# Four graph layers: the opening, two gaps and the perceptron remade, and the issuing of transfers moved between engines in the attention passes

## The chip, the cores and the metric

The kernel runs on one core of a Trainium2 chip. The metric is device time in microseconds (us) of one launch. The engines are called TensorE (PE in the rows; PEld is its weight load), VectorE (DVE), ScalarE (ACT), GpSimd (POOL) and SyncE (SP). A "q" behind the name of an engine (SPq) marks work of its queue, as the issue of a DMA.

## What is computed

A graph of 6250 nodes with 256 features and 106,250 edges (sorted by destination, self loops among them) goes through four layers. Each is added to its input and normalised.

```python
def gat(x, W, att_src, att_dst, bias):              # 4 heads of 64
    h = x @ W
    alpha = leaky_relu(a_src[src] + a_dst[dst])      # a = (h * att).sum(-1), per head
    e = exp(alpha - segment_max(alpha, dst)[dst])
    return segment_sum(e / segment_sum(e, dst)[dst] * h[src], dst) + bias
def gin(h):
    z = (1 + eps) * h + segment_sum(h[src], dst)
    z = relu(z @ W1 + b1) @ W2 + b2
    return relu(layernorm(z + h) * gamma + beta)
def relations(h, weight):                            # 16 relation matrices
    return segment_sum(einsum('ni,rio->rno', h, weight)[edge_type, src] * edge_weight, dst)

x = layernorm(x + gat(x, ...L0))
x = layernorm(x + gin(x))
x = layernorm(x + gat(relu(gat(x, ...L2a)), ...L2b))
x = layernorm(x + relations(x, W3))
```

## The kernel before

**Tiling.** The edges lie in 831 tiles of 128. A tile is summed into blocks of 128 nodes by a matrix product with a one-hot matrix; where a tile reaches into a second block it is taken twice, so there are 879 steps. Fifteen steps are a batch (`K = 15`), there are 59 batches (the last has 9 steps), and gathered rows lie in three slots of a batch each (`SLOTS = 3`). The nodes are 49 blocks in seven groups of seven (`GROUP = 7`).

**Stages.** They run one after the other, and each ends with a barrier of all engines (`graph_layers`, L2070): `lay_out_and_project` (index tables and the first projection), `aggregate_attention` a0, `finish_first`, `aggregate` a1, `perceptron`, `aggregate_attention` a2, `finish_second`, `aggregate_attention` a3, `finish_third` (the relation products), `aggregate` a4, `last_norm`. Three of them are attention passes: the first (a0), the second (a2) and the third (a3).

**Opening.** VectorE computes index columns. For eight tables TensorE turns seven squares of 128 each (L309) through two PSUM buffers and ScalarE copies each square (L373), 56 copies, with a projected block of the first layer in between. Gates follow: TensorE L320, VectorE copies L505, and casts L515. Then VectorE adds the bias to x for each of seven groups (L524) and splits the scores (L702 to L706). The projected rows are stored by SyncE (L623).

**An attention pass.** GpSimd gathers a tile's rows with one indirect DMA each (L867), into the slot that the batch before the last but one has left. VectorE writes, in the first pass only, the "turned" table of a batch (L1037) from a broadcast of places (L888); SyncE stores it (keep, L906), and the later passes load it again (L894) in place of computing it. TensorE makes the node scores (L927), VectorE reduces them (L1042), joins them with the rows' scores (L1049), and after a segmented maximum ScalarE takes the exponential (L979) and weighs the rows (L984, 60 instructions a batch in `weigh`). TensorE sums (L954) against one-hots that VectorE makes (L996), and VectorE adds the sums up (L1015). VectorE works a batch's head for the next batch among the tiles of this one. In all passes SyncE issues places or the turned table (480 KB), the marks of segments (L901) and keep, each behind a semaphore:

```python
                for q in range(BATCHES):
                    load(q, q // SLOTS, q % SLOTS)
```

In the second and third pass SyncE also fetches one tile in each of the batches 8, 16, ... 56 (`TAKEN`), 16 rows in each batch, of 1 KB each (`RowFetch`: `indices` L725, `bring` L738, `put` L745), into one of two holding buffers, and puts the tile into its slot when it is free; GpSimd leaves that gather out. ScalarE's loop over batches is a hardware loop over three slots (`all_batches`).

**finish_first.** For each group GpSimd multiplies a node's own row (L1416), VectorE averages (L1437, L1438), adds to x (L1541), takes the statistics and factors (L550 to L566), ScalarE scales (L574), TensorE turns and multiplies by W1 (L1497), ScalarE copies the turned blocks (L1517) and VectorE the products (L1534).

**The first aggregate** begins with seven additions of VectorE over all groups (L1350), ahead of its loop.

**The perceptron** is a pipeline in ticks of one group. In tick t VectorE, for group t, adds z to the kept x (L1894, `evacuate`), for t−1 takes statistics (L550), multiplies by gamma (L1898), adds beta (L1901) and adds to x (L1905), takes the statistics of the second norm for t−2, and makes the kept copy of t+1 (L1886). ScalarE applies both norms for a whole group at once (L574), and from t = 3 on TensorE projects the blocks of group t−3 for the next layer. There are 7 + 3 ticks.

**finish_second.** VectorE prepares the next weights (L679 to L691), then averages the groups.

## Time and profile before

| what | value |
|---|---|
| runs | 6744.8, 6751.52, 6764.16 us, median 6751.52 |
| the profiled execution | 6746.06 us, its span 6744.3 us |
| granted TensorE clock, mean | 0.793 |
| busy share: TensorE, VectorE, ScalarE, GpSimd | 69%, 64%, 47%, 61% |
| DMA | 891.78 MB, mean 132 GB/s |

The rows below are from this one execution. Times are us from the start of the span unless marked ns. In a row of windows each engine has its busy time with the number of instructions, then the granted TensorE clock, the mean busy share of the 16 DMA engines, and GB/s. In a timeline a row is start, duration, engine, line, operation, result <- operands; a bracket is idle time of the engine just before, and what ended it; rows of equal instructions in succession are drawn together (xN), with the duration from the first start to the last end.

### The profile page before, as it was taken

Reading aid. Unit: us, or ns where it says so; the run is one execution under the profiler, and the core shown is the slowest. Engines: PE = TensorE matmul, PEld = TensorE weight load, DVE = VectorE, ACT = ScalarE, POOL = GpSimd, SP = SyncE. Lnnn points to the kernel's source line nnn. Section 1 sums busy time; section 2 is a strip of 40 time slices with the busy share of each in tenths; the row PEclk is TensorE's granted clock in tenths of the full one; section 3 lists DMA queues with packets and bytes.
Section 4 is the critical chain, followed back from the end, with each engine's and each line's share of the span. In section 5 each row is a group of like instructions: output and inputs, shape, how many; then the busy total and the mean of one; then the engine's idle time right before and its main releaser. Section 6 shows DMA issues by size and latency. Waiting matters only on the chain. (4 is left out here: it accounts for less than half of the span.)

```text
span 6744.3 us, 115386 instructions
## 1 busy us (share of the span) xinstructions
PE 4684.8 (69%) x15413; PEld 3010.4 (45%) x15413; DVE 4348.5 (64%) x15043; ACT 3136.4 (47%) x12043; POOL 4090.9 (61%) x4303
## 2 busy tenths in 40 slices
PE   5777777555655566777777677777789998555554
PEld 4444444343434344444444444444544444334433
DVE  4888888855555566887877777788871001555555
ACT  3777777510000015888888577787853332000000
POOL 2777777347777732777777277777720002777776
PEclk8777777778787877777777777777789999877787
DMA  5555555333333322544545444554544444333334
GB/s 164 158 164 164 162 163 163 114 92 112 111 111 112 111 62 75 140 140 140 140 140 140 132 137 139 140 142 138 140 150 161 162 152 138 110 112 111 111 111 122
DMA packets 459776, 891.78 MB, mean 132 GB/s; under 512 B 96962, under 2 KB 292494, under 8 KB 459182
## 3 DMA queue, kind: packets, MB, share of 16 engines
q0 software_dynamic: 204336, 574.37, 30.9%
q1 hardware_dynamic: 239233, 300.19, 13.6%
q10 hardware_dynamic: 15628, 11.14, 0.6%
q8 instruction: 165, 2.70, 0.2%
q14 instruction: 414, 3.38, 0.2%
HBM read 710.63 MB, written 168.96 MB: 130 GB/s over the span
## 5 line engine op out<-in xcount | busy, mean ns | idle before, releaser
L867 POOL DMA_INDIRECT sb_a_rows<-gat_rows,sb_src_rows x2623 | 2499.5, 953 | 1217.6 <-issue 1201.9
L984 ACT ACTIVATE sb_a_rows<-sb_a_rows,sb_a_ex 128x65 f32<-128x65 f32 x10548 | 2547.0, 335 | 5.7
L954 PE MATMUL ps_a_psum<-sb_a_rows,sb_a_onehot 128*128 128x268 f32 x5274 | 2011.3, 529 | 408.4 <-DVE sb_a_onehot L996 241.7
L1309 PE MATMUL ps_a_psum<-sb_a_rows,sb_a_onehot 128*128 x3516 | 1175.5, 491 | 883.0 <-ACTq L1294 564.4
L954 PEld LDWEIGHTS ps_a_psum<-sb_a_rows,sb_a_onehot 128*128 128x128 f32 x5274 | 1230.9, 255 | 941.5 <-DVE sb_a_onehot L996 671.5
L1309 PEld LDWEIGHTS ps_a_psum<-sb_a_rows,sb_a_onehot 128*128 128x128 f32 x3516 | 808.9, 243 | 1250.0 <-issue 1118.5
L1253 POOL DMA_INDIRECT sb_a_rows<-relation_rows,sb_tile_rows x810 | 767.9, 948 | 980.6 <-POOLq L2070 733.0
L1015 DVE TENSOR_TENSOR sb_sums<-sb_sums,ps_a_psum 128x268 f32 x2460 | 1053.6, 428 | 36.4 <-PE ps_a_psum L954 22.3
L1253 POOL DMA_INDIRECT sb_a_rows<-node_rows,sb_tile_rows x810 | 773.1, 954 | 309.0 <-issue 278.3
L996 DVE TENSOR_SCALAR sb_a_onehot<-sb_iota_f,sb_place 128x128 f32<-128x128 f32 x2637 | 811.3, 308 | 48.3 <-issue 47.1
L1680 PE MATMUL ps_rel_py<-sb_rel_w,sb_rel_xt 128*128 128x512 f32 x1568 | 683.4, 594 | 0.5 <-ACT sb_rel_xt L1688 0.5
L927 PE MATMUL ps_a_pnode<-sb_scores,sb_a_turned 128*128 x2655 | 351.1, 193 | 426.5 <-issue 368.0
L1323 DVE TENSOR_SCALAR sb_a_onehot<-sb_iota_f,sb_place,sb_edge_w 128x128 f32<-128x128 f32 x879 | 332.5, 379 | 361.5 <-POOLq L1246 183.8
L1337 DVE TENSOR_TENSOR sb_sums<-sb_sums,ps_a_psum 128x256 f32 x879 | 370.7, 422 | 268.8 <-PE ps_a_psum L1309 254.9
L1337 DVE TENSOR_TENSOR sb_x<-sb_x,ps_a_psum 128x256 f32 x879 | 370.6, 422 | 250.8 <-PE ps_a_psum L1309 241.7
L927 PEld LDWEIGHTS ps_a_pnode<-sb_scores,sb_a_turned 128*128 128x128 bf16 x2655 | 265.9, 101 | 587.7 <-issue 520.2
L1850 ACT ACTIVATE sb_mlp_ht<-ps_mlp_pt 128x256 f32<-128x256 f32 x49 | 18.2, 384 | 1056.0 <-PE ps_mlp_pt L1813 1054.8
L560 ACT ACTIVATE sb_end_std<-sb_end_std 128x7 f32<-128x7 f32 x7 | 1.5, 209 | 1039.8 <-DVE sb_end_std L555 1039.8
L1680 PEld LDWEIGHTS ps_rel_py<-sb_rel_w,sb_rel_xt 128*128 128x128 f32 x1568 | 295.5, 191 | 353.3 <-issue 352.4
L1697 ACT ACTIVATE sb_rel_out<-ps_rel_py 128x512 f32<-128x512 f32 x392 | 234.0, 597 | 438.8 <-PE ps_rel_py L1680 438.8
L979 ACT ACTIVATE sb_a_ex<-sb_a_alpha 128x124 f32<-128x124 f32 x177 | 54.3, 307 | 778.2 <-DVE sb_a_alpha L1127 778.2
L1319 DVE TENSOR_SCALAR sb_a_onehot<-sb_iota_f,sb_place 128x128 f32<-128x128 f32 x879 | 273.8, 312 | 183.6 <-issue 99.9
(207 smaller groups left out, 3412.9 us busy)
## 6 DMA issues: line engine op xcount, KB each, us to landing
relation_rows<-sb_rel_out SPq DMA_DIRECT2D x98, 1024.0 KB, 4.4
sb_a_turned<-edge_to_node SPq DMA_DIRECT2D x118, 480.0 KB
sb_a_rows<-gat_rows,sb_src_rows POOLq DMA_INDIRECT x2623
sb_a_sp_held<-gat_rows SPq DMA_DIRECT2D x1792, 1.0 KB
sb_a_places<-places_in_block SPq DMA_DIRECT2D x59, 480.0 KB
edge_to_node<-sb_a_turned SPq DMA_DIRECT2D x59, 480.0 KB
sb_a_sp_held<-node_rows SPq DMA_DIRECT2D x1664, 1.0 KB
sb_a_sp_held<-relation_rows SPq DMA_DIRECT2D x1664, 1.0 KB
```

What stands on the lines that cost most here:

```text
L867: pool.indirect_dma_start(out=G[:, q % SLOTS, k, :], out_offset=None, in_=g.table, in_offset=bass.IndirectOffsetOnAxis(ap=g.rows[:, q * K ...
L927: last = nc.tensor.matmul(p_node[:, k * 6 * HEADS:(k + 1) * 6 * HEADS], turned01[:, k * P:(k + 1) * P], g.scores[:, bass.ds(blk[k], 1), :, ...
L954: nc.tensor.matmul(p_sum[:, k % OHS, 0:ROW], onehot[:, k % OHS, :], G[:, b, k, :], start=True, stop=True).then_inc(summed, 1)
L984: last = act.activation(part, part, ACT.Copy, scale=ex[:, b, k * HEADS + h:k * HEADS + h + 1])
L996: dve.tensor_scalar(onehot[:, k % OHS, :], g.iota_f[:, :], g.place[:, bass.ds(s, 1)], None, ALU.is_equal)\
L1015: dve.tensor_tensor(acc, acc, p_sum[:, k % OHS, 0:ROW], ALU.add)\
L1253: pool.indirect_dma_start(out=G[:, t % HOLD, :], out_offset=None, in_=table, in_offset=bass.IndirectOffsetOnAxis(ap=rows[:, t:t + 1], axis ...
L1309: nc.tensor.matmul(p_sum[:, k % OHS, 0:DIM], onehot[:, k % OHS, :], flat(G[:, bass.ds(slot[k], 1), :]), start=True, stop=True).then_inc(su ...
L1319: dve.tensor_scalar(onehot[:, k % OHS, :], g.iota_f[:, :], g.place[:, bass.ds(s, 1)], None, ALU.is_equal)\
L1323: dve.tensor_scalar(onehot[:, k % OHS, :], g.iota_f[:, :], g.place[:, bass.ds(s, 1)], weights[:, bass.ds(s, 1)], ALU.is_equal, ALU.mult).t ...
L1337: dve.tensor_tensor(acc, acc, p_sum[:, k % OHS, 0:DIM], ALU.add)\
L1680: last = self.nc.tensor.matmul(self.p_y[:, n % self.BANKS, :], self.xT[:, j % 2, f * P:(f + 1) * P], self.w3[:, f, n * self.PAIR:(n + 1) * ...
```

## The change

Opening: a table is turned in two parts of four and three squares and copied by two instructions of 512 and 373 columns; `prepare` of the projection runs ahead of the wait for `bdone`; bias additions of groups 0 to 2 run before the gates, of group 3 inside their loop, of 4 to 6 after them. Attention: SyncE fetches a tile in each of the batches 4, 8, ... 56, 14 in all, and now in the first pass too; it has one holding buffer and fetches 128 rows straight, then waits until the slot is free and puts the tile. ScalarE issues keep, places or turned table, and marks for the next batch ahead of weighing a batch, in a program written out for all batches. `fwd` and `diag`, and `seg`, `t1` and `t2` share memory. `finish_first`: eight parts, of which the first two have two and five blocks, and ScalarE in place of VectorE copies the products. First aggregate: the beginning additions run group by group in the loop, whose first four batches are written out. `finish_second`: its own rows are loaded ahead of the weights, and `prepare` runs after the first average. Perceptron: three kept buffers, eleven ticks (`LAG = 4`), statistics of the first norm and both scalings block by block, gamma and beta on GpSimd.

```diff
--- before.py
+++ after.py
...
-TAKEN = range(8, BATCHES - 1, 8)
+TAKEN = range(4, BATCHES - 1, 4)
...
-    TURNS = 2
+    PARTS = ((0, 4), (4, CHUNKS))
...
-                    for c in range(CHUNKS):
-                        n = a * CHUNKS + c
-                        if n >= TURNS:
-                            pe.wait_ge(saved, n - TURNS + 1)
-                        nc.tensor.transpose(p_tr[:, n % TURNS, 0:P], arr[:, a, c, :], g.ident[:, :])\
-                            .then_inc(turned, 1)
+                    for i, (c0, c1) in enumerate(PARTS):
+                        if a:
+                            pe.wait_ge(saved, (a - 1) * 2 + i + 1)
+                        for c in range(c0, c1):
+                            last = nc.tensor.transpose(p_tr[:, i, (c - c0) * P:(c - c0 + 1) * P],
+                                                       arr[:, a, c, :], g.ident[:, :])
+                        last.then_inc(turned, 1)
...
-                    for c in range(CHUNKS):
-                        z = min((c + 1) * P, TILES if a >= 6 else STEPP)
-                        n = a * CHUNKS + c
-                        act.wait_ge(turned, n + 1)
-                        act.activation(OUTS[a][:, c * P:z], p_tr[:, n % TURNS, 0:z - c * P],
+                    for i, (c0, c1) in enumerate(PARTS):
+                        z = min(c1 * P, TILES if a >= 6 else STEPP)
+                        act.wait_ge(turned, 2 * a + i + 1)
+                        act.activation(OUTS[a][:, c0 * P:z], p_tr[:, i, 0:z - c0 * P],
...
+                pr.prepare(dve)
                 dve.wait_ge(bdone, 1)
...
+                def add_bias(c):
+                    dve.wait_ge(pr.turned, (c + 1) * GROUP)
+                    dve.tensor_tensor(g.X[:, group_of(c), :], g.X[:, group_of(c), :],
+                                      bias_sb[:, :].unsqueeze(1).to_broadcast([P, GROUP, DIM]),
+                                      ALU.add).then_inc(biased, 1)
+
+                dve.wait_ge(bias_in, 16)
+                for c in range(3):
+                    add_bias(c)
                 diagonals(0)
                 for c in range(CHUNKS):
                     z = min((c + 1) * P, STEPP)
+                    if c == 4:
+                        add_bias(3)
...
-                dve.wait_ge(bias_in, 16)
-                for c in range(GROUPS):
-                    dve.wait_ge(pr.turned, (c + 1) * GROUP)
-                    dve.tensor_tensor(g.X[:, group_of(c), :], g.X[:, group_of(c), :],
-                                      bias_sb[:, :].unsqueeze(1).to_broadcast([P, GROUP, DIM]),
-                                      ALU.add).then_inc(biased, 1)
+                for c in range(4, GROUPS):
+                    add_bias(c)
                 pr.split(dve)
...
+    def stats_one(self, dve, w, b, y):
+        w.inc(dve.bn_stats(self.stats[:, b, :], y(b)))
+
+    def spread_end(self, dve, w, a, z):
+
+        w.settle(dve)
+        for b in range(a, z):
+            w.inc(dve.bn_aggr(self.mv[:, b, :], self.stats[:, b, :]))
+        w.settle(dve)
+        dve.tensor_scalar(self.std[:, a:z], self.mv[:, a:z, 1], LN_EPS, None, ALU.add)\
+            .then_inc(self.var_ok, 1)
+
+    def apply_one(self, act, n, b, y):
+
+        act.wait_ge(self.coef_ok, n + 1)
+        act.activation(y(b), y(b), ACT.Identity, scale=self.inv[:, b:b + 1],
+                       bias=self.shift[:, b:b + 1]).then_inc(self.applied, 1)
...
-        fwd = sb.sb(f"{tag}_fwd", [KH, P], FP32)
-        seg = sb.sb(f"{tag}_seg", [KH, P], FP32)
-        diag = sb.sb(f"{tag}_diag", [KH, 2, KH], FP32)
+        fwd_all = sb.sb(f"{tag}_fwd", [P, P], FP32)
+        seg_all = sb.sb(f"{tag}_seg", [P, P], FP32)
+        fwd, seg = fwd_all[0:KH, :], seg_all[0:KH, :]
+        diag = fwd_all[0:KH, 0:2 * KH].rearrange("p (a e) -> p a e", a=2)
         last_max = sb.sb(f"{tag}_last_max", [P, HEADS, HK], FP32)
         so_far = sb.sb(f"{tag}_so_far", [P, HEADS, HK], FP32)
         first_max = sb.sb(f"{tag}_first_max", [P, HEADS, HK], FP32)
         final = sb.sb(f"{tag}_final", [P, HEADS, HK], FP32)
-        t1 = sb.sb(f"{tag}_t1", [P, K, HEADS], FP32)
-        t2 = sb.sb(f"{tag}_t2", [P, K, HEADS], FP32)
+        t1 = seg_all[:, 0:KH].rearrange("p (k h) -> p k h", k=K)
+        t2 = seg_all[:, KH:2 * KH].rearrange("p (k h) -> p k h", k=K)
...
-        taken = () if first else TAKEN
-        if not first:
-            by_sp = RowFetch(nc, sem, sb, f"{tag}_sp", ENG.SP, g.rows, g.table, ROW, 2)
+        by_sp = RowFetch(nc, sem, sb, f"{tag}_sp", ENG.SP, g.rows, g.table, ROW, 1)
...
-                for q in range(BATCHES):
-                    load(q, q // SLOTS, q % SLOTS)
+                for i, q in enumerate(TAKEN):
+                    by_sp.indices(sp, i, q * K + K - 1)
+                    if i:
+                        by_sp.wait_put(sp, i - 1)
+                    by_sp.bring(sp, i, 0, P)
+                    sp.wait_ge(summed, q * K + K)
+                    by_sp.put(sp, i, G[:, q % SLOTS, K - 1, :])
...
+                def keep(q):
+
+                    act.wait_ge(t01_ok, q + 2)
+                    act.dma_start(flat(g.turned01[q * P:(q + 1) * P, :, :]), turned01[:, :])\
+                        .then_inc(t01_kept, 16)
+
+                def load(q):
+
+                    if first:
+                        act.wait_ge(t01_ok, q + 1)
+                        act.dma_start(places[:, :], g.places[q * K:(q + 1) * K, :]
+                                      .rearrange("k e -> (k e)").partition_broadcast(P))\
+                            .then_inc(places_in, 16)
+                    else:
+                        act.wait_ge(node_ok, q + 1)
+                        act.dma_start(turned01[:, :], flat(g.turned01[q * P:(q + 1) * P, :, :]))\
+                            .then_inc(t01_in, 16)
+                    act.wait_ge(diag_ok, q + 1)
+                    act.dma_start(marks[:, :], g.marks[q * K:(q + 1) * K, :, :]
+                                  .rearrange("k h e -> (k h) e")).then_inc(marks_in, 16)
+
                 def weigh(q, i, b):
                     act.wait_ge(dif_ok, q + 1)
                     act.activation(ex[:, b, :], A[:, 0:TOP], ACT.Exp).then_inc(ex_ok, 1)
@@ -985,7 +998,13 @@
                                                   scale=ex[:, b, k * HEADS + h:k * HEADS + h + 1])
                         last.then_inc(weighted, 1)
 
-                all_batches(act, weigh)
+                load(0)
+                for q in range(BATCHES):
+                    if first:
+                        keep(q)
+                    if q + 1 < BATCHES:
+                        load(q + 1)
+                    weigh(q, q // SLOTS, q % SLOTS)
...
+                def begin(c):
+
+                    own = into[:, group_of(c), 0:DIM]
+                    dve.scalar_tensor_tensor(
+                        out=own, in0=own, scalar=one_eps[:, 0:1],
+                        in1=bias[:, :].unsqueeze(1).to_broadcast([P, GROUP, DIM]),
+                        op0=ALU.mult, op1=ALU.add).then_inc(begun, 1)
...
+                        if b1 is not None and isinstance(s, int) and s < BLOCKS:
+
+                            if s % GROUP == GROUP - 3 and s // GROUP + 1 < GROUPS:
+                                begin(s // GROUP + 1)
+                            if s % GROUP == 0:
+                                dve.wait_ge(begun, 2 + s // GROUP)
...
+                    begin(0)
+                for q in range(4):
+                    turn(q, q // SLOTS, q % SLOTS)
...
-        cuts = [(c * GROUP, (c + 1) * GROUP) for c in range(GROUPS)]
+        cuts = [(0, 2), (2, GROUP)] + [(c * GROUP, (c + 1) * GROUP) for c in range(1, GROUPS)]
...
+                        if n >= 2:
+                            evacuate(n - 2)
+
+                def evacuate(n):
...
+                    act.wait_ge(mult, n + 1)
+                    act.activation(g.sums[:, n, 0:DIM], p_y[:, n % TS, 0:DIM], ACT.Copy)\
+                        .then_inc(evac, 1)
...
+                at.load(sp, 0)
                 pr.load_weights(sp)
-                at.load(sp, 0)
...
+                    if c == 0:
+                        pr.prepare(dve)
...
+    NR = 3
+    LAG = 4
...
+            @block.gpsimd
+            def _(pool):
+                pool.wait_ge(vecs_in, 16 * 3)
+                for n in range(BLOCKS + 1):
+                    if n < BLOCKS:
+                        pool.wait_ge(ln1.applied, n + 1)
+                        pool.tensor_tensor(r(n), r(n), vec[:, 1, :], ALU.mult).then_inc(scaled, 1)
+                    if n:
+                        pool.wait_ge(scaled, n)
+                        pool.tensor_tensor(r(n - 1), r(n - 1), vec[:, 2, :], ALU.add)\
+                            .then_inc(shifted, 1)
...
+                        if k and there(t - 1):
+                            ln1.apply_one(act, t - 1, (t - 1) * GROUP + k - 1, r)
+                        if k and there(t - 3):
+                            ln2.apply_one(act, t - 3, (t - 3) * GROUP + k - 1, x)
...
+                    if there(t - 3):
+                        ln2.factors(dve, w, t - 3, *span(t - 3))
+                    if there(t):
+                        dve.wait_ge(kept, t + 1)
                     for k in range(GROUP):
-                        if layer:
-                            evacuate(t, k)
-                        if k == 0 and one:
-                            dve.wait_ge(evac, t * GROUP)
-                            ln1.spread(dve, w, *span(t - 1), r)
-                        if k == 2 and one:
+                        n = t * GROUP + k
+                        if there(t):
+                            evacuate(n)
+                            if k:
+                                dve.wait_ge(evac, n)
+                                ln1.stats_one(dve, w, n - 1, r)
+                        if k == 0 and there(t - 1):
                             ln1.factors(dve, w, t - 1, *span(t - 1))
-                        if k == 3 and two:
+                        if k == 2 and there(t - 2):
+                            add(t - 2)
+                        if k == 3 and there(t + 1):
+                            keep(t + 1)
+                        if k == 4 and there(t - 2):
                             dve.wait_ge(used, t - 1)
                             ln2.spread(dve, w, *span(t - 2), x)
-                        if k == 5 and one:
-                            with_gamma(t - 1)
-                        if k == 5 and two:
-                            ln2.factors(dve, w, t - 2, *span(t - 2))
-                        if k == 6 and one:
-                            with_beta(t - 1)
-                            add(t - 1)
-                    if t + 1 < GROUPS:
-                        if t:
-                            dve.wait_ge(used, t)
-                        keep(t + 1)
+                    if there(t):
+                        dve.wait_ge(evac, (t + 1) * GROUP)
+                        ln1.stats_one(dve, w, (t + 1) * GROUP - 1, r)
+                        ln1.spread_end(dve, w, *span(t))
```

## Rows read from the trace of the kernel before

**Rows 1.** Windows: first attention pass, gap, perceptron, second attention pass; busy by engine.

```profile
127.70:1276.90 1149.20, 816.44 (x2879) 534.58 (x2879) 922.94 (x3532) 867.15 (x3575) 840.98 (x879) 0.74 0.54 158
1276.90:1411.60 134.70, 67.09 (x294) 54.65 (x294) 92.77 (x199) 45.08 (x106) 22.44 (x7) 0.74 0.31 100
2438.00:2648.60 210.60, 137.93 (x588) 109.45 (x588) 129.37 (x337) 101.96 (x309) 0.01 (x1) 0.84 0.12 38
2648.60:3773.90 1125.30, 820.23 (x2879) 537.77 (x2879) 890.99 (x3473) 890.49 (x3594) 828.99 (x872) 0.75 0.49 137
```

**Rows 2.** Groups of instructions, 2750 to 3700 us: count, busy, mean ns, idle before.

```profile
L867 POOL DMA_INDIRECT sb_a_rows<-gat_rows,sb_src_rows x757 | 719.7, 951 | 230.7 <-issue 229.4 <-PE ps_a_psum L954 1.2
```

**Rows 3.** Waits, 2750 to 3700 us: total, times, longest.

```profile
DVE sb_a_sm L1049 <- DMA sb_a_rows<-gat_rows,sb_src_rows: 43.8, 29, 5.2
```

**Rows 4.** Waits, 300 to 1200 us, first attention pass.

```profile
ACT sb_a_ex L979 <- DVE sb_a_alpha L1127: 197.7, 47, 5.6
...
POOL sb_a_rows L867 <- PE ps_a_psum L954: 9.4, 20, 2.4
...
DVE sb_a_sm L1049 <- DMA sb_a_rows<-gat_rows,sb_src_rows: 0.6, 1, 0.6
```

**Rows 5.** Source line L373: duration min/median/max ns, first and last start.

```profile
L373 ACT ACTIVATE sb_src_rows<-ps_w_p_tr x7: 269/277/298, 54.9 to 57.0; 128x128 uint32<-128x128 f32 x6, 128x117 uint32<-128x117 f32 x1
```

**Rows 6.** Timeline, VectorE, 83 to 109 us: start, us, [idle before].

```profile
83.45 0.42 DVE L505 COPY sb_sums<-ps_w_p_tr 128x256 f32<-128x256 f32 x1 [19.48 <-PE ps_w_p_tr L320]
...
108.49 13.65 DVE L524 TENSOR_TENSOR sb_x<-sb_x,sb_p_bias 128x1792 f32<-128x1792 f32 x7
```

**Rows 7.** Source line L1697: a 512-column copy on ScalarE.

```profile
L1697 ACT ACTIVATE sb_rel_out<-ps_rel_py x392: 597/597/598, 4997.1 to 5679.3; 128x512 f32<-128x512 f32 x196
```

**Rows 8.** Timeline, first attention pass, 734 to 772 us.

```profile
734.82 0.81 DVE L1037 TENSOR_SCALAR sb_a_turned<-sb_a_places,sb_iota_p 128x1920 bf16<-128x1920 bf16 x1
734.88 10.40 ACT L984 ACTIVATE sb_a_rows<-sb_a_rows,sb_a_ex 128x65 f32<-128x65 f32 x43
...
735.66 0.33 SPq L906 DMA_DIRECT2D edge_to_node<-sb_a_turned  x1
...
750.29 14.49 ACT L984 ACTIVATE sb_a_rows<-sb_a_rows,sb_a_ex 128x65 f32<-128x65 f32 x60
...
754.36 0.71 DVE L1037 TENSOR_SCALAR sb_a_turned<-sb_a_places,sb_iota_p 128x1920 bf16<-128x1920 bf16 x1
...
771.25 0.72 DVE L1037 TENSOR_SCALAR sb_a_turned<-sb_a_places,sb_iota_p 128x1920 bf16<-128x1920 bf16 x1
```

**Rows 9.** Busy time by window of 1 us, first attention pass.

```profile
742.00:743.00 1.00, 1.00 (x4) 0.69 (x3) 0.43 (x2) 1.00 (x5) 0.69 (x2) 0.50 0.53 159
```

**Rows 10.** Groups of instructions, 1276 to 1412 us.

```profile
L1534 DVE COPY sb_sums<-ps_f_py 128x256 f32<-128x256 f32 x49 | 19.4, 421 | 25.6 <-PE ps_f_py L1497 25.6
```

**Rows 11.** Timeline, gap after the first attention pass.

```profile
1282.39 6.38 POOL L1416 TENSOR_TENSOR sb_f_t<-sb_f_own_rows,sb_f_self_w 128x1792 f32<-128x1792 f32 x2 [40.60 <-DMA sb_f_own_rows<-gat_rows]
...
1285.74 4.91 DVE L1437 TENSOR_TENSOR sb_f_t<-sb_f_t,sb_sums 128x1792 f32<-128x1792 f32 x1 [5.50 <-POOL sb_f_t L1416]
...
1383.75 0.17 DVE L566 SCALAR_TENSOR_TENSOR sb_f_shift<-sb_f_mv,sb_f_inv 128x7 f32<-128x7 f32 x1
```

**Rows 12.** Source line L1886: duration min/median/max ns, first and last start.

```profile
L1886 DVE TENSOR_TENSOR sb_mlp_r<-sb_x,sb_mlp_vec x7: 2018/2026/2029, 2445.1 to 2576.8; 128x1792 f32<-128x1792 f32 x7
```

**Rows 13.** Timeline, perceptron, TensorE at the start of a tick.

```profile
2552.74 0.44 PE L1813 MATMUL ps_mlp_pt<-sb_ident,sb_sums 128*128 128x128 f32 x2 [3.97 <-ACT sb_x L574]
```

**Rows 14.** Timeline of SyncE: rows of a tile; indices and first row.

```profile
1430.17 39.80 SPq L738 DMA_DIRECT2D sb_a_sp_held<-node_rows  x76
...
2804.39 0.49 SPq L725 DMA_DIRECT2D sb_a_sp_idx<-sb_src_rows  x1
2808.07 1.11 SPq L738 DMA_DIRECT2D sb_a_sp_held<-gat_rows  x3
```

**Rows 15.** Timeline, gap before the third attention pass.

```profile
3780.63 0.50 DVE L685 COPY sb_p_wx<-sb_p_w 128x256 f32<-128x256 f32 x2 [3.07 <-DMA sb_p_att<-L_gnn_att_dst]
```

181 lines of the change are left out of this document (64 added, 117 removed).

## The prediction

> **What bounds the kernel now.** I cut the span into its stages (busy time by window) and asked in each which engine never rests. An attention pass lasts about as long as GpSimd takes to issue its gathers: 872 of them in the 1125.3 us of the second [rows 1]. The instruction is 0.951 us long and the next one comes 230.7/757 = 0.305 us later, 1.255 us apiece, nearly all of the rest being its own issue [rows 2]. VectorE there stood 43.8 us of 950 waiting for gathered rows [rows 3]: GpSimd sets the pace in the second pass, and the third looks like it. The first attention pass is the exception: in 900 us VectorE waited once for rows, 0.6 us, and GpSimd 9.4 us for slots [rows 4]. VectorE's chain through a batch sets the end, and GpSimd keeps up with it. Between passes GpSimd is idle, so each gap is paid in full: 127.7 us ahead of the first pass, 134.7 us after it, 210.6 us of perceptron [rows 1]. A result within 0.3%, some 20 us, can't be told from no change.
>
> **Opening, −15.5 us.** Eight tables are turned by 56 small copies, the first at 54.9 us [rows 5]; VectorE's wait for them ends at 83.45 [rows 6]: (83.45−54.9)/8 = 3.57 us a table, one projected block of some 1.1 us in between. Now two wide copies replace seven. A 512-column copy is 0.60 us [rows 7], the 373-column one I put at 0.5; 1.1 and the block make 2.2 to 2.3, so 1.3 us are saved eight times: 10.3. VectorE stands idle for 19.5 us before the gates; four of the seven bias additions of 1.95 us (13.65 in all, after the gates now [rows 6]) move into that wait or between gates: 7.8 more off its path. The stores of the projection follow ScalarE, which gets only part of the 10.3 (its last ones wait for its own later blocks), and their landing would then come some 3 us behind VectorE. So 15.5 in place of 18. Bounds −11 and −17.
>
> **First attention pass, +7 us.** GpSimd loses 14 gathers, 17.5 us, but isn't the bound, so they count nothing. What matters is who issues the transfers. SyncE issues keep (480 KB out) at 735.66, right after the turned table of 734.82 is made [rows 8], and places (480 KB in) behind it. ScalarE will issue both before it weighs batch q, so after it ended batch q−1: 734.88+10.40 = 745.28. The table is next written at 754.36. I put the pair's landing at 6.4 us after keep's issue: in the seventh microsecond the DMA share is 0.53 at 159 GB/s [rows 9], the mean of the pass being 0.54 and 158 [rows 1], so only gathers are left. 9.1 us are there for 6.4: nearly 3 over. But the batches are uneven. The next table follows 19.5 us after the last in one and 16.9 (771.25−754.36) in the other; in a short one, one in four, ScalarE ends at 750.29+14.49 = 764.78 and 6.5 us are left, nothing over. I take 0.5 us on 15 short batches: 7. ScalarE's own 1.1 us of issuing goes into its wait for VectorE, 197.7 us over 47 batches, 4.2 each [rows 4], so free; without that cover it would be 1.1 × 59 = 65. Bounds 0, and +30 (2 us on each short batch).
>
> **Gap after the first pass, −25 us.** VectorE is busy 92.8 of 134.7 us [rows 1]. 49 evacuations of 0.42 us (20.6) and their 25.6 us of waits for TensorE [rows 10] leave it: 46. The last factors are at 1383.75 [rows 11], and the 21.5 us behind them are two groups of evacuation, a tail that stays, because ScalarE's scaling, TensorE's two products and the copy still follow the last group. 46−21.5 = 25. ScalarE, busy 45 us, takes 49 × 0.4 more between its copies. The first part is two blocks now, where two GpSimd multiplications of 3.2 us came first and VectorE's took 4.91 instead of 2.02 beside one [rows 11, 12]. Bounds −17, if ScalarE's copies stretch the tail, and −29, if the first part gives its wait back.
>
> **First aggregate, 0.** Seven begin additions of 2 us go into the loop; the same gathers follow.
>
> **Perceptron, −42 us.** The keep steps, one a tick, go from 2445.1 to 2576.8, six ticks of 22 us [rows 12]; the full ones among them are longer, 24. VectorE is busy 129.4/7 = 18.5 us a group [rows 1]. The multiplication by gamma and the addition of beta, as large as the keep step's 2.02, go to GpSimd: 14.4 are left. TensorE has 137.9 us at a granted clock of 0.84 [rows 1], at full clock 116, or 16.5 a tick, and each full tick it also stands 3.97 us until ScalarE has scaled a group in a row [rows 13]; both scalings come block by block now. I put the ticks at 15.6, 10, 15.5, 15.5, then 19 three times (two layers at once, TensorE's 16.5 not quite packed), then 12.3, 9.5, 9.5, 9.3, one tick more than before: 154.5 us from 2445.1, where the stage now ends its last evacuation some 197 after that. Bounds: 22 in the three full ticks and 8 more in the others, −25; all ticks at the sum of their busiest engine, −57. GpSimd's 1792 columns took 3.2 us [rows 11], so 98 steps of 0.46, 6.4 a tick, are no bound.
>
> **Second and third attention passes, −8.8 us each.** Fourteen tiles instead of seven leave GpSimd: 7 × 1.255 [rows 2]. VectorE had 43.8 us to give in 950 [rows 3]. SyncE fetches a tile row by row: 76 rows took 39.8 us, so 128 take 67.0; the indices 3.7 (2808.07−2804.39) [rows 14], the put 0.5, in all 71 to 73. Four batches of 59 gathers take 59 × 1.255 = 74.0. It fits with 1 to 3 us over. What is queued behind SyncE's wait for a free slot is only its next tile. ScalarE's transfer of 480 KB is one instead of two; at half of 6.4 us it hides in the same room. Bounds 0 and −9.
>
> **Gap before the third attention, −2.** VectorE waits 3.07 us for a weight before its first scaling [rows 15]; its own rows come first now. Bounds 0, −3.
>
> **Sum:** −15.5+7−25−42−8.8−8.8−2 = −95. The profiled execution took 6746.1 us (span 6744.3); the median of runs is 6751.5, 5.4 above. 6746.1−95 = 6651; as a median 6657.
>
> **Rivals.** (A) ScalarE's transfers land late; this one ends slower. Place: VectorE's wait before it writes the turned table. If the pair takes x us more than I put it at (behind 128 row transfers of SyncE and the gathers), 44 long batches lose x−3 and 15 short ones x. At x = 5: 88+75 = 163, against 102 saved elsewhere: 6807, as a median 6813. It makes the kernel slower at all from x = 4 or so. For: the room shrinks from 18 us to 9.1 and 6.5. Against: the transfers and their engines are the same. 7%.
> (B) SyncE becomes the pace: a cycle of 76 us or more, and every fourth batch waits for its put. The 17.6 are lost: 6675. For: 1 to 3 us are all the room [rows 14]. 12%.
> (C) The gaps give less: −11, −17 and −30 for the perceptron, 24 us short: 6681. For: the ticks are my schedule, and VectorE's step took 4.91 us beside a GpSimd multiplication [rows 11]. If GpSimd's 45 us (98 × 0.46) stop each keep and add they meet, 28 of VectorE's 150 us, that is 8 us. 14%.
> The Trainium skill ("SBUF — State Buffer", section "SBUF: two separate sides") says that a VectorE step with two SBUF inputs and a GpSimd step that reads SBUF hold their shared port pair as an exclusive lock, which speaks against moving gamma and beta; by it the 8 us are lost whole. Rows 11 agree with it.
> (D) The first pass gains too, half of its 17.5, because GpSimd's 9.4 us of waits [rows 4] show how little slack there is, and no transfer is late: 16 us more, 6641. 12%.
> (E) The change doesn't do what it says: the steps that come block by block leave full ticks at 24, so of the perceptron nothing is gained: 6699. 5%.
> As summed: 50%.
>
> The range takes in B with C, and D with the lower bounds of two gaps: 6620 to 6710. Faster by over 0.3% (below 6731) are all cases but A and some mixtures near it: 0.90; same 0.04; slower 0.06.
>
> **What would show each step.** First gather near 112 us. Then the first pass: few waits of VectorE with a transfer as releaser, under 10 us in all, where A wants over 100; 1149 us long by the windows now, 1156 expected. 865 gathers in each pass, 1.255 apart in the later two; VectorE's wait for rows a little down from 43.8; a stop for SyncE's put at every fourth batch would be B. The gap after the first pass near 110. The perceptron near 168, keep steps in its full ticks 19 us apart. I am wrong if the first pass takes over 1170, if the perceptron stays above 186, or if the later passes don't shorten.

## The result and the profile after

The changed kernel takes 6643.85 us (median, 6639.58 to 6648.45, 4 runs) where the kernel before took 6752.19 in its runs: ratio 0.9838, 95% interval 0.9821 to 0.9855, 108 us less. The prediction was 6657, a range of 6620 to 6710. The profiled execution took 6645.55 us, its span 6643.7. The sum came out near by luck: one of its terms, the first attention pass, has the wrong sign.

I set the two spans against each other by the starts of GpSimd's first and last gather of each pass (L867 before, L891 after, L1253 and L1272 in the aggregates):

| stretch | before | after | change | forecast |
|---|---|---|---|---|
| opening, to the first gather | 127.8 | 115.2 | −12.6 | −15.5 |
| first attention pass | 1113.1 | 1096.5 | −16.6 | +7 |
| gap behind it | 170.8 | 148.0 | −22.8 | −25 |
| first aggregate | 1019.7 | 1025.0 | +5.3 | 0 |
| gap with the perceptron | 217.2 | 181.9 | −35.3 | −42 |
| second attention pass | 1093.4 | 1087.9 | −5.5 | −8.8 |
| gap | 116.2 | 112.5 | −3.7 | −2 |
| third attention pass | 1094.0 | 1085.0 | −9.0 | −8.8 |

They add up to −100.2; the spans differ by 100.6. Each figure is from one execution before and one after; where the same stage ran unchanged in the kernels of the experiments, its spread is given below. In the same order as [rows 1], the busy time by window of the changed kernel, with the third pass added (length, engines, clock, DMA share, GB/s):

```profile
115.20:1247.00 1131.80, 830.89 (x2879) 536.42 (x2879) 930.70 (x3538) 868.62 (x3576) 834.06 (x865) 0.74 0.56 163
1247.00:1359.70 112.70, 65.96 (x294) 53.38 (x294) 75.44 (x151) 57.40 (x155) 23.10 (x8) 0.78 0.36 118
2391.00:2566.60 175.60, 128.01 (x588) 102.45 (x588) 105.70 (x323) 98.97 (x308) 87.43 (x99) 0.88 0.14 46
2566.60:3691.70 1125.10, 822.33 (x2883) 532.72 (x2883) 893.09 (x3486) 868.51 (x3576) 825.48 (x865) 0.75 0.50 139
3767.00:4883.00 1116.00, 824.00 (x2879) 533.87 (x2879) 893.17 (x3474) 867.28 (x3576) 822.63 (x865) 0.75 0.50 139
```

865 gathers in each attention pass, VectorE's work in the gap down from 92.8 to 75.4 us, ScalarE's up from 45 to 57, and 87 us of GpSimd in the perceptron. In the first pass GpSimd waits for nothing but its own issue now, which the waits between 300 and 1200 us show (total, times, longest):

```profile
ACT sb_a_ex L992 <- DVE sb_a_alpha L1146: 187.5, 48, 4.9
...
PE ps_a_pnode L919 <- issue: 79.0, 36, 3.4
...
DVE sb_a_sm L1068 <- DMA sb_a_rows<-gat_rows,sb_src_rows: 13.8, 16, 2.8
...
POOL sb_a_rows L891 <- PE ps_a_psum L946: 0.3, 1, 0.3
```

Against [rows 4] GpSimd's waits for a slot are gone (0.3 for 9.4 us), and VectorE waits 13.8 us for rows where it waited 0.6. TensorE's idle time by "issue" ahead of the node scores was 117.2 us in the same window before. What that issue is shows in TensorE's queue: a register load of the batch's 15 block numbers stands there (L832 before, L856 after; count, then min/median/max ns). Before the change:

```profile
L832 PEldq TENSOR_LOAD <-sb_block_of x47: 1574/4512/4936, 314.3 to 1192.1; - x47
```

and after it:

```profile
L856 PEldq TENSOR_LOAD <-sb_block_of x49: 1574/3577/4062, 299.1 to 1198.4; - x49
```

3.58 us in place of 4.51 in the median. The shortest, 1.57, stand in every fourth batch in both, and in the kernel before those are the short batches (16.9 us for 19.5 in [rows 8], about what the load is shorter). In the second pass of the kernel before, where no turned table is stored, the median is 3.57.

How ScalarE issues its transfers, in a timeline of the first pass (start, us):

```profile
697.83 2.73 ACT L997 ACTIVATE sb_a_rows<-sb_a_rows,sb_a_ex 128x65 f32<-128x65 f32 x11
...
700.36 0.33 ACTq L972 DMA_DIRECT2D edge_to_node<-sb_a_turned  x1
...
700.46 0.57 ACT L997 ACTIVATE sb_a_rows<-sb_a_rows,sb_a_ex 128x65 f32<-128x65 f32 x2
...
700.94 0.82 ACT L997 ACTIVATE sb_a_rows<-sb_a_rows,sb_a_ex 128x65 f32<-128x65 f32 x3
...
701.66 1.53 ACT L997 ACTIVATE sb_a_rows<-sb_a_rows,sb_a_ex 128x65 f32<-128x65 f32 x6
...
711.74 0.72 DVE L1056 TENSOR_SCALAR sb_a_turned<-sb_a_places,sb_iota_p 128x1920 bf16<-128x1920 bf16 x1
...
719.26 0.33 ACTq L972 DMA_DIRECT2D edge_to_node<-sb_a_turned  x1
...
730.77 0.71 DVE L1056 TENSOR_SCALAR sb_a_turned<-sb_a_places,sb_iota_p 128x1920 bf16<-128x1920 bf16 x1
```

The keep of 700.36 is issued while eleven weighings that stand ahead of it in the program (two, three and six after it) are still to be carried out, up to 703.2: the queue of ScalarE runs 2.8 us ahead of its engine, and by the same eleven in every batch but the first. From there to the next table it is 11.4 us, and 11.5 from the next keep. Over all 58 batches the room is 9.12 us at the least and 11.6 in the median, and no table waited.

SyncE in the second pass, a put, the indices, the rows and the next put:

```profile
2709.20 0.51 SPq L770 DMA_DIRECT2D sb_a_rows<-sb_a_sp_held  x1
2709.76 0.59 SPq L750 DMA_DIRECT2D sb_a_sp_idx<-sb_src_rows  x1
2713.77 65.95 SPq L763 DMA_DIRECT2D sb_a_sp_held<-gat_rows  x128
2783.07 0.49 SPq L770 DMA_DIRECT2D sb_a_rows<-sb_a_sp_held  x1
```

128 rows take 65.95 us. The put comes 3.35 us after the last row, some 1.5 of that for landing, and the cycle is 73.9 us: GpSimd's pace for four batches sets it, with about 2 us over. VectorE's waits for rows in that pass, 2670 to 3600 us:

```profile
DVE sb_a_sm L1068 <- DMA sb_a_rows<-gat_rows,sb_src_rows: 53.3, 48, 2.5
```

They rose, from 43.8 us in 950 [rows 3] to 53.3 in 930, where the prediction had them a little down. The pass is still GpSimd's: 864 steps from gather to gather in 1087.9 us are 1.259 us each.

### The profile page after: what moved, and what is told of

Same layout as the page of the kernel before. It is cut to its first block and busy times, and to the rows that moved or that the text cites. A ratio compares the mean times of both kernels' runs of the same rounds, so it can differ in the third digit from the quotient of the medians.

```text
span 6643.7 us, 126219 instructions
## 1 busy us (share of the span) xinstructions
PE 4686.9 (71%) x15413; PEld 2994.8 (45%) x15413; DVE 4313.4 (65%) x14986; ACT 3120.3 (47%) x12035; POOL 4164.6 (63%) x4374
## 5 line engine op out<-in xcount | busy, mean ns | idle before, releaser
L891 POOL DMA_INDIRECT sb_a_rows<-gat_rows,sb_src_rows x2595 | 2482.2, 957 | 1000.0 <-issue 998.2
L1272 POOL DMA_INDIRECT sb_a_rows<-relation_rows,sb_tile_rows x810 | 767.7, 948 | 980.5 <-issue 951.8
L1272 POOL DMA_INDIRECT sb_a_rows<-node_rows,sb_tile_rows x810 | 776.1, 958 | 301.2 <-issue 215.2
```

Source lines behind the costliest of these rows:

```text
L891: pool.indirect_dma_start(out=G[:, q % SLOTS, k, :], out_offset=None, in_=g.table, in_offset=bass.IndirectOffsetOnAxis(ap=g.rows[:, q * K ...
L1272: pool.indirect_dma_start(out=G[:, t % HOLD, :], out_offset=None, in_=table, in_offset=bass.IndirectOffsetOnAxis(ap=rows[:, t:t + 1], axis ...
```

## The experiments

Each is an edit of the changed kernel, timed against the kernel before. "Pass" is from the first to the last gather's start. T is the theory that transfers issued early stretch TensorE's register load and so make VectorE's chain the bound of the pass, where with late ones GpSimd is. R is that GpSimd's gathers set the pace all along and it does not matter who issues the transfers, or when.

**SyncE issues in the first pass, GpSimd gathers all of it.**

```diff
+        taken = range(0) if first else TAKEN
...
+                if first:
+                    for q in range(BATCHES):
+                        load_and_keep(q)
...
-                    if first:
-                        keep(q)
-                    if q + 1 < BATCHES:
+                    if not first and q + 1 < BATCHES:
                         load(q + 1)
```

> The changed kernel with the first attention pass put back: SyncE issues keep, places and marks in it, GpSimd gathers all 879 tiles. Theory T (SyncE's transfers right behind the turned table hold up TensorE's and VectorE's next instructions, and that is what made the pass chain-bound) and rival R (GpSimd's gathers were the pace of this pass all along, the issuer is of no account) both expect the pass to go from 1096.5 us between its first and last gather back to about 1113, and the kernel to be 16 to 17 us over the changed one, about 6660. It fixes the size of what the other three have to explain.

Pass 1115.8 us (1113.1 in the kernel before), 6662.26 us, ratio 0.9867 (0.9851 to 0.9883). The register load's median is 4.5 us again. The two changes of the pass together are worth 19.

**The same, with 7 tiles fetched by SyncE.**

```diff
-        taken = range(0) if first else TAKEN
+        taken = range(8, BATCHES - 1, 8) if first else TAKEN
```

> As the run before it, but SyncE also fetches 7 tiles in the first pass, 16 rows in each batch between its transfers, so GpSimd gathers 872. T: the chain still sets the pace, the pass stays at 1110 to 1114 us. R: it loses 7 gathers of 1.269 us and takes about 1104. TensorE's idle time by issue ahead of the node scores between 300 and 1200 us: about 117 us in both.

Pass 1102.7, so 13.1 shorter for 7 gathers of 1.27 (8.9); ratio 0.9853 (0.9837 to 0.987). By the two forecasts this speaks for R and against T, and even R gives too little. But the run didn't hold the chain where it was, as both forecasts had it. Behind its row transfers SyncE issued places 10.0 us after the table in the median, where it was 1.1 in the run before; keep stayed at 0.74. The load shrank, TensorE's issue came to 101.0 us, not to 117 (121.1 in the run before), and VectorE's wait for the node scores to 72.2 from 85.5:

```profile
L858 PEldq TENSOR_LOAD <-sb_block_of x47: 1572/4308/4805, 314.0 to 1186.4; - x47
```

```profile
PE ps_a_pnode L951 <- issue: 101.0, 33, 4.0
...
DVE sb_a_node_scores L1092 <- PE ps_a_pnode L951: 72.2, 34, 2.4
```

So VectorE's chain itself was shorter, by 13.3 us of this wait in 900, about what the pass lost, and the run can't tell T from R. In its median batch places starts only after the load has ended, so keep alone stretched the load to 4.31 us, most of the way.

**ScalarE issues, GpSimd gathers all 879 tiles of the first pass.**

```diff
+        taken = range(0) if first else TAKEN
...
-                for i, q in enumerate(TAKEN):
+                for i, q in enumerate(taken):
```

> The changed kernel, but in the first pass GpSimd gathers all 879 tiles and SyncE none; ScalarE issues the transfers. T: GpSimd is now the pace, 878 x 1.269 = 1114 us, VectorE waits for gathered rows 25 us or more between 300 and 1200 us (13.8 in the changed kernel, 0.6 before), and TensorE's idle time by issue ahead of the node scores stays near 79 us. R: also 1113, but with VectorE's waits for rows as before, under 5 us, and TensorE's idle time back near 117.

Pass 1112.8; 6653.86 us, 0.9859 (0.9842 to 0.9875). The load and VectorE's waits for rows:

```profile
L858 PEldq TENSOR_LOAD <-sb_block_of x47: 1576/3568/3587, 314.0 to 1190.0; - x47
```

```profile
DVE sb_a_sm L1070 <- DMA sb_a_rows<-gat_rows,sb_src_rows: 40.2, 33, 3.1
```

As T has it: the chain has room (40 us in 900), GpSimd is the pace, 1.267 us a gather, and TensorE's issue is 87.9 us, where R wanted it near 117. The later issue alone is worth 3 us, because GpSimd stood right behind the chain.

**Keep and places issued early, by ScalarE.**

```diff
+BETWEEN = 6
...
+                        if between is not None and k == BETWEEN:
+                            between()
...
-                    weigh(q, q // SLOTS, q % SLOTS)
+                    weigh(q, q // SLOTS, q % SLOTS,
+                          (lambda: moved(q + 1)) if first and q + 1 < BATCHES else None)
```

> The changed kernel, but in the first attention pass ScalarE issues keep and places in the middle of the weighing before, about when the turned table is ready, as early as SyncE did before the change; marks stay where they are. Theory T (a transfer of 960 KB right behind the table stretches TensorE's register load of block numbers from 3.57 to 4.5 us, and with it VectorE's chain): the load's median between 300 and 1200 us goes back to 4.3 or more, VectorE's waits for gathered rows fall from 13.8 us to under 5, and the pass takes 1098 to 1103 us in place of 1096.5. Rival (the load got shorter because another engine issues or because SyncE's program is another): it stays at 3.6, and the pass at 1096 to 1097.

`moved` is keep and the places of the next batch. Pass 1116.5 us with 865 gathers; 6666.95 us, 0.9877 (0.9861 to 0.9894). 20 us longer than the changed kernel, more than I expected. Register load, and waits between 300 and 1200 us:

```profile
L858 PEldq TENSOR_LOAD <-sb_block_of x47: 1573/4602/5122, 297.6 to 1180.9; - x47
```

```profile
PE ps_a_pnode L921 <- issue: 115.9, 36, 4.3
...
DVE sb_a_onehot L1029 <- issue: 36.9, 55, 1.0
...
POOL sb_a_rows L893 <- PE ps_a_psum L948: 31.7, 27, 3.2
...
ACT sb_a_rows L1005 <- issue: 1.1, 6, 0.2
```

The engine that issues is the changed kernel's, the number of gathers too; only the moment is the old one. The load is back at 4.60, TensorE's issue at 115.9, VectorE waits for no row at all, and GpSimd waits 31.7 us for slots: the pass is as long as with 879 gathers. Two rivals can be read off. ScalarE now issues in the midst of its weighing, but that held it up by 1.1 us in all. And VectorE's own issue ahead of the one-hots is back too (36.9 us; 35.9 before, 1.1 in the changed kernel), but it lies ahead of a longer wait for the scores, so it isn't what ends last:

```profile
704.88 0.36 DVE L1029 TENSOR_SCALAR sb_a_onehot<-sb_iota_f,sb_place 128x128 f32<-128x128 f32 x1 [0.89 <-issue]
...
707.51 0.53 DVE L1075 TENSOR_REDUCE sb_a_node_scores<-ps_a_pnode 128x120 f32<-128x360 f32 x1 [1.99 <-PE ps_a_pnode L921]
```

That settles the cause: R falls. With the early transfers the chain is the bound and 14 gathers less are worth nothing (1116.5 against 1113.1 and 1115.8); with the late ones they are worth 1112.8 − 1096.5 = 16.3.

**Keep and places issued late, after the exponential.**

```diff
+BETWEEN = 0
...
-                    if first:
-                        keep(q)
...
-                    weigh(q, q // SLOTS, q % SLOTS)
+                    weigh(q, q // SLOTS, q % SLOTS, moved if first else None)
```

> The changed kernel, but in the first pass ScalarE issues keep and places only after the exponential of its batch, some 5 us later than in the changed kernel. By the prediction's margins (3 us in a long batch, none in a short one) the pass grows by 44 x 2 + 15 x 5 = 163 us, to 1260. If the transfers are done sooner than the 6.4 us that I read from the traffic, or the chain has slack behind the turned table, it grows by much less: at a margin of 5 us or more in each batch not at all, 1097.

Pass 1135.4, 39 us more, not 163 and not 0; 6679.3 us, 0.9891 (0.9875 to 0.9908). VectorE's waits at the table in 900 us, and one of them:

```profile
DVE sb_a_turned L1068 <- DMA sb_a_places<-places_in_block: 55.9, 41, 3.0
```

```profile
729.12 0.33 ACTq L974 DMA_DIRECT2D edge_to_node<-sb_a_turned  x1
...
735.55 0.72 DVE L1068 TENSOR_SCALAR sb_a_turned<-sb_a_places,sb_iota_p 128x1920 bf16<-128x1920 bf16 x1 [1.62 <-DMA sb_a_places<-places_in_block]
```

From keep to the table 6.43 us, with a wait that the transfer ended; 54 of the 58 tables behind the first waited 0.1 us or more, and the table came 6.5 us after keep in the median. The landing of 6.4 us of the prediction was right. The 163 were wrong in two ways. The waits for places are 75 us in the whole pass: the room had been 11.6 us, so 5 over the landing and not 3. And the pass grew by only 39 of them, because TensorE's register load runs meanwhile: its issue ahead of the scores is 19.8 us in the 900, for 79.0, and VectorE's wait for the scores 27.3, for 75.3.

**Begin additions at once.**

```diff
-                    begin(0)
+                    for c in range(GROUPS):
+                        begin(c)
```

> The changed kernel with the seven begin additions of the first aggregate at once ahead of its loop again. In the changed kernel seven single gathers there take 2.2 to 3.1 us in place of 1.25, one beside each addition, and the aggregate's 810 gathers 1025.0 us where they took 1019.7. If the additions in the loop are the cause the aggregate goes back to 1019 to 1021 us, and the kernel gains 4 to 5; if not, it stays at 1024.

The aggregate took 1019.6 us, as expected (1022.1 to 1026.1 in the eleven executions with the additions in the loop); 6637.54 us, 0.9834 (0.9818 to 0.9851). GpSimd beside an addition in the changed kernel:

```profile
1362.29 0.95 POOL L1272 DMA_INDIRECT sb_a_rows<-node_rows,sb_tile_rows  x1 [0.30 <-issue]
1363.54 2.33 POOL L1272 DMA_INDIRECT sb_a_rows<-node_rows,sb_tile_rows  x1 [0.30 <-issue]
1366.17 0.94 POOL L1272 DMA_INDIRECT sb_a_rows<-node_rows,sb_tile_rows  x1 [0.30 <-issue]
...
1362.96 2.08 DVE L1350 SCALAR_TENSOR_TENSOR sb_sums<-sb_sums,sb_a_eps,sb_a_bias 128x1792 f32<-128x1792 f32 x1
```

A gather of 0.95 us takes 2.33 beside an addition of 2.08 us, and so seven times. With the additions in a row (GpSimd, then VectorE):

```profile
1358.69 1.66 POOL L1272 DMA_INDIRECT sb_a_rows<-node_rows,sb_tile_rows  x1 [0.30 <-issue]
1360.65 1.69 POOL L1272 DMA_INDIRECT sb_a_rows<-node_rows,sb_tile_rows  x1 [0.30 <-issue]
...
1357.44 14.06 DVE L1350 SCALAR_TENSOR_TENSOR sb_sums<-sb_sums,sb_a_eps,sb_a_bias 128x1792 f32<-128x1792 f32 x7
```

a gather takes 1.66 to 1.69, so 0.7 more where it was 0.9 to 1.8.

**Gamma and beta on VectorE.**

```diff
+                    w.step(dve, dve.tensor_tensor(group(c), group(c), every(1), ALU.mult))
+                    w.step(dve, dve.tensor_tensor(group(c), group(c), every(2), ALU.add))
```

> The changed kernel's perceptron with gamma and beta back on VectorE, for a whole group ahead of its add; all else of the new schedule stays. Price by VectorE's own time: 14 steps of 2.02 us are 28 us, less some 3.6 us that its keep and add steps lose beside GpSimd now (2.36 and 2.20 in place of 2.02), and less what VectorE waits for TensorE in a tick (29.7 us in all). If the waits absorb it: the gap from the last gather of the first aggregate to the first of the second pass goes from 182 to about 190; if none of it is absorbed, to 206.

The gap is 202.3 us, 20.4 more, 0.9853 (0.9837 to 0.987): little of the 28 us (24 with what keep and add get back) is absorbed.

**Gamma and beta in wide pieces on GpSimd.**

```diff
-                for n in range(BLOCKS + 1):
+                parts = [(c * GROUP + a, c * GROUP + z) for c in range(GROUPS)
+                         for a, z in ((0, 4), (4, GROUP))]
...
+                for i in range(len(parts) + 1):
```

> The changed kernel's perceptron with GpSimd's gamma and beta in two pieces a group (4 and 3 blocks) in place of seven: 28 steps for 98. GpSimd took 0.87 to 0.98 us for 256 columns and 3.2 us for 1792, so a group costs some 7.5 us in place of 13. If GpSimd's pace is part of the 20.4 us tick or of the tail (VectorE waited 3.5 us for it in two last ticks), the gap of 182 us shrinks by 2 to 6; if it was off the path, nothing; if wider steps block VectorE's two-operand steps longer, it grows by up to 5.

225.0 us, 43 more, a clear miss; 0.9895 (0.9879 to 0.9912). Groups of instructions:

```profile
L1869 POOL TENSOR_TENSOR sb_mlp_r<-sb_mlp_r,sb_mlp_vec 128x1024 f32<-128x1024 f32 (+1 forms) x14 | 32.6, 2332 | 0.0
...
L1955 DVE SCALAR_TENSOR_TENSOR sb_x<-sb_mlp_r,sb_x 128x1792 f32<-128x1792 f32 x7 | 17.3, 2478 | 36.6 <-POOL sb_mlp_r L1869 36.6
```

GpSimd's whole work fell from 91 to 65 us, but a piece begins only after its last block is scaled, and its two steps take 1.8 us each (three blocks) or 2.35 (four), over 3 where one meets a wide step of VectorE, so the group is ready later: VectorE stands 36.6 us for it.

**ScalarE scales a group in a row.**

```diff
-                        if k and there(t - 1):
+                        if k == 3 and there(t - 1):
+                            for j in range(*span(t - 1)):
```

> The changed kernel's perceptron with ScalarE scaling a whole group in a row again (the first norm behind the third block, the second at the end of the tick), gamma and beta still on GpSimd. TensorE stood 3.97 us a tick for this before, in three full ticks and three of the tail. If it stands again: 7 ticks of 4 us, 20 to 28 us more, and the gap of 182 us is 202 to 210. If the tick of 20.4 us is set by VectorE or GpSimd instead, 190 or less.

206.0 us, 24 more, inside the forecast for a stall; 0.988 (0.9865 to 0.9895). But the stall isn't the one of [rows 13]:

```profile
PE ps_p_pt L661 <- ACT sb_x L580: 5.7, 6, 1.0
```

TensorE waits 5.7 us in all for a scaled block, as it needs only the first. The 24 us are VectorE's for the most part: beside the changed kernel it waits 7.9 us more for GpSimd ahead of its add (11.4 for 3.5), 7.7 more for ScalarE's part of the factors (14.0 for 6.3) and 6.7 more at the end of the stage (21.1 for 14.4), which is 22 of them.

**Seven equal parts behind the first pass.**

```diff
-        cuts = [(0, 2), (2, GROUP)] + [(c * GROUP, (c + 1) * GROUP) for c in range(1, GROUPS)]
+        cuts = [(c * GROUP, (c + 1) * GROUP) for c in range(GROUPS)]
```

> The changed kernel, but the gap after the first attention pass has seven equal parts again in place of eight with two small ones first; ScalarE still copies TensorE's products. My sum put about 3 us of the 25 on the small first part (the wait of 5.5 us for GpSimd's first multiplication and its own stretched step) and the rest on the copies. So the gap from last to first gather, 147 us in most runs, goes to about 150 to 152; if the small parts made ScalarE and TensorE start much earlier, to 155 or more.

The gap is 144.9 us, no longer than the 141 to 151 of the executions with eight parts; 0.9837 (0.9822 to 0.9852). The small parts are worth nothing that shows. The copies' move is what is left for the 23; no run puts the copies back, so this is argued from the rows and not shown.

**Prepare in its old place in the opening, and both repairs together.**

```diff
-                pr.prepare(dve)
                 dve.wait_ge(bdone, 1)
...
                 w.step(dve, dve.memset(mrow[:, :, P:P + 1], 0.0))
+                pr.prepare(dve)
```

> The changed kernel with the opening's prepare in its old place, behind all of the index work. The first table gather is at 28.2 us. If only the tables are on the path the first gather of the pass comes at 110 to 112 as in the run with prepare in the middle; if ScalarE's projection is, which starts at 36 us as before the change, it comes 8 to 12 us later than with prepare early, at 119 to 124.

> The changed kernel with two parts put right: the begin additions of the first aggregate at once ahead of the loop, and the opening's prepare behind the making of the tile numbers, where it can't hold up GpSimd's first gathers. The first gives 5 us (1019.6 for 1024 in the run with it alone). In the opening GpSimd's first gather of tables comes at 28.2 us again (28.9 to 30.8 in most runs of the changed opening) and the pass's first gather 1.5 to 4 us sooner, at 109 to 112, if that part is on the path; if the projection, which then starts some 3 us later on ScalarE, ends the stage, it comes at 113 to 118. Together 6634 to 6638 us as a median, below the changed kernel's 6643.9.

The first gather of the pass came at 109.4 us with prepare back, and at 110.6 with it in the middle; in the eleven executions with prepare early that were profiled, at 110.7 to 116.0. So the projection isn't what ends the stage, against my second guess. Seven of the eleven came at 110.7 to 112.0, with the tables' rows landed at 47.1 to 48.7; four at 114.6 to 116.0, with the rows landed at 50.8 to 51.9. The move costs next to nothing in the one kind and some 5 us in the other; with prepare back or in the middle there is one execution each. The medians can't show it: 6652.41 us (6633.6 to 6660.0), 0.9846 (0.9831 to 0.9861), and both repairs 6644.53 us, 0.9833 (0.982 to 0.9846), not the 6634 to 6638 that I expected, beside 0.9838 for the changed kernel. A version that is clearly better than it was not found.

## Why the prediction was right, and where it was not

**Opening, −15.5.** Measured −12.6, and −15.8 to −17.1 in seven of the ten other executions with this opening. The copies took 0.97 us a table for two, a table 1.88 us, so the tables gave more than the 1.3 each that I put. What I didn't see is the wait that prepare brings ahead of the tile numbers. VectorE, then GpSimd, in the changed kernel:

```profile
18.86 0.49 DVE L710 COPY sb_p_wx<-sb_p_w 128x256 f32<-128x256 f32 x2 [6.26 <-DMA sb_p_att<-L_gnn_att_dst]
...
23.03 0.17 DVE L419 COPY sb_w_bcol<-ps_w_p_tr 128x14 f32<-128x14 f32 x1
...
29.82 1.14 POOL L235 DMA_INDIRECT sb_w_rowi<-edge_table,sb_w_tid  x1 [25.80 <-DMA weight_table<-sb_w_fill_f]
```

VectorE waits 6.26 us for a weight, prepares until 22.9, and copies the boundaries at 23.03 where it did at 21.87; GpSimd's first gather of tables is at 29.8 in place of 28.2, and the tables' rows, which landed at 47.1, at 51.2. As far as the rows tell, this is the 3 us, and it differs from one execution to the next.

**First attention pass, +7.** This step failed. It added 7 us for late transfers and put the 14 gathers at nothing; measured −16.6, with no transfer late and the gathers worth 16. Two parts of it were sound: VectorE's chain was the bound in the kernel before, and 14 gathers alone are worth nothing (the early run). And the room for late transfers was sized wrongly, since ScalarE's queue issues them 2.8 us ahead of its engine: 9.1 and 6.5 us were 11.9 and 9.3, and the least is 9.12. But the size of the wait would only have made it 0. The sign came from what I held for a constant: TensorE's issue ahead of the node scores. I had it before me as "issue" and didn't ask what it issued. It is a register load that a pair of transfers of 960 KB, started while it runs, stretches by 0.9 us in three batches of four. Moved away, the chain falls behind GpSimd, and the gathers pay. My rival D had the direction, with half the size (half of 17.5, where 16.3 came), but by a wrong reason, GpSimd's low waits: they were low with the early transfers too (12.2 us with 879 gathers), and there the 14 gathers bring nothing.

**Gap behind it, −25.** Measured −22.8, within its bounds (−20 to −30 over the other executions with eight parts). By the rows the copies did it, which no run tests; the smaller first part, which my upper bound counted, gives nothing.

**First aggregate, 0.** Measured +5.3. I counted the additions and the gathers, not their meeting. The Trainium skill ("SBUF — State Buffer", section "SBUF: two separate sides") says that a VectorE step with two SBUF inputs and a GpSimd step that reads SBUF lock each other out; the gathers beside the additions agree, 2.33 us for 0.95.

**Perceptron, −42.** Measured −35.3. The full tick is 20.4 us (keep steps at 2453.43, 2473.82 and 2494.25), not 19. The last of these ticks in a window, and GpSimd's multiplications by their durations (min/median/max ns), then the groups of instructions:

```profile
2473.82:2494.25 20.43, 17.30 (x86) 14.60 (x85) 14.12 (x45) 14.13 (x47) 13.30 (x15) 0.92 0.14 48
```

```profile
L1855 POOL TENSOR_TENSOR sb_mlp_r<-sb_mlp_r,sb_mlp_vec x49: 719/728/2505, 2416.2 to 2534.1; 128x256 f32<-128x256 f32 x49
```

```profile
L1858 POOL TENSOR_TENSOR sb_mlp_r<-sb_mlp_r,sb_mlp_vec 128x256 f32<-128x256 f32 x49 | 48.0, 980 | 0.0
L1855 POOL TENSOR_TENSOR sb_mlp_r<-sb_mlp_r,sb_mlp_vec 128x256 f32<-128x256 f32 x49 | 42.7, 871 | 63.2 <-ACT sb_mlp_r L580 63.2
...
L1934 DVE TENSOR_TENSOR sb_mlp_r<-sb_x,sb_mlp_vec 128x1792 f32<-128x1792 f32 x7 | 16.5, 2362 | 7.5 <-DMA sb_mlp_vec<-L_gnn_beta 7.5
...
L1944 DVE SCALAR_TENSOR_TENSOR sb_x<-sb_mlp_r,sb_x 128x1792 f32<-128x1792 f32 x7 | 15.4, 2199 | 3.5 <-POOL sb_mlp_r L1858 3.5
```

Two terms were mis-sized. TensorE works 17.3 us of that tick and waits 3.1 for a copy of ScalarE's, together the 20.4, where I had 16.5 and 2.5. VectorE stands 5.6 us in it for products and never for GpSimd. And GpSimd's step is 0.73 us in 87 of the 98, where I worked out 0.46 from a step seven times as wide whose second operand is laid out otherwise (one weight for 64 columns, where gamma has one for each); the other eleven each begin beside a keep or an add of VectorE and take 2.5. With 13 us a tick GpSimd is still no bound, as I said, but VectorE waits 3.5 us for it in the two last ticks. Its keep and add take 2.36 and 2.20 for 2.02, 3.6 us in all, of the 8 that I had put in rival C. The three full ticks (19.3, 20.4 and 20.4) are together 3.1 us longer than three of 19, and with the wait of 3.5 that is the size of the 6.7; the shorter ticks at both ends I haven't set against the forecast, whose eleven ticks add up to 154.2 and not to 154.5. The move was right in direction: back on VectorE gamma and beta cost 20 us more.

**Second and third passes, −8.8 each.** Measured −5.5 and −9.0; in the other twelve executions that were profiled the second took 1085.9 to 1088.8 us, so −4.6 to −7.5. SyncE kept up as worked out, with 2 us over, and rival B didn't come. What is missing in the second is that a gather took 1.259 us there, not 1.255; why isn't shown. **Gap ahead of the third, −2.** Measured −3.7.

**The sum** was near by luck: 24 us too pessimistic in the first pass, against 3, 2, 5, 7 and 3 too optimistic elsewhere. The 13 us between the forecast of 6657 and the 6644 measured are 5 of the sum, and 7 because the profiled execution was taken to lie 5.4 us under the median and this time lay 1.7 above it.

## What to carry to other kernels

Idle time by "issue" ahead of an instruction is a thing to open, not a constant: look in the engine's queue for what stands there, and at what the queues are moving at that moment. Two engines whose waits are both small pace a loop together; taking work from one pays only once the other has room, so test the pair, not each alone. A step that is split costs its fixed part again in each piece (three of GpSimd's blocks 2.2 us, one piece of three 1.8), and a piece that is made wider to save that part is ready later: size both from a row of the same shape and layout, and look at the durations of the single steps, as a mean of 0.9 us can be many of 0.73 and a few of 2.5.

## What the runs showed of the hardware

TensorE's register load of 15 block numbers took 3.57 us in three batches of four and 1.57 in the fourth; where 960 KB of transfers started while it ran, the median over all batches was 4.5 to 4.6, whichever engine issued them. ScalarE's DMA issue ran 2.8 us (eleven instructions) ahead of its engine. A GpSimd multiplication or addition of 128x256 took 0.73 us, one of 128x768 1.8, one of 128x1024 2.35; beside a VectorE step of 128x1792 with two inputs in SBUF the one of 128x256 took 2.5. Beside VectorE's additions of 128x1792 a gather of 0.95 us took 1.66 to 1.69 when they ran in a row, and 1.9 to 2.8 when they stood apart.
